# Two-layer graph network: root behind the copies in the middle node stage, and features and skip parts kept as one row

## The edit

ScalarE's root moves to the end of its step. The mixed columns are ordered skips first (96 scalar, 96 vector), then the picked 160; the first mixing matmul therefore writes two pieces of 96 columns (the scalar weights padded with zeros to 192). ScalarE copies them into the tile that holds x2, and the tile is stored as `kept` (x2 and skips, 352 columns) and `mixed` (picked, 160 columns). The last stage loads `kept` alone beside the sums; `to_source_order` loads whole rows of `mixed`.

```diff
@@ between
-        xo, mo = several(U, "x2", [P, D]), several(U, "mixed", [P, MIXED])
+        xo = several(U, "x2", [P, D + MIXED])
...
-                nc.scalar.copy(mo[u][:, :], kps[u % 2][:, 0:MIXED]).then_inc(made, 1)
+                nc.scalar.copy(xo[u][:, D:D + MIXED], kps[u % 2][:, 0:MIXED]).then_inc(made, 1)
 
             def step(b, u, k):
-                if not before(b, 1) and exists(shifted(b, u, k, -1, U)[0], nb):
-                    deviation(*shifted(b, u, k, -1, U))
                 if exists(shifted(b, u, k, 1, U)[0], nb):
                     take_sums(*shifted(b, u, k, 1, U))
                 if not before(b, 3) and exists(shifted(b, u, k, -3, U)[0], nb):
                     take_h(*shifted(b, u, k, -3, U))
                 if not before(b, 4):
                     outputs(*shifted(b, u, k, -4, U))
+                if not before(b, 1) and exists(shifted(b, u, k, -1, U)[0], nb):
+                    deviation(*shifted(b, u, k, -1, U))
...
-                nc.tensor.matmul(kps[v][:, 0:96 + MS], hT[v][0:MS, 0:P], Wn["s1"][0:MS, :], start=True, stop=True)
-                nc.tensor.matmul(kps[v][:, 96 + MS:MIXED], hT[v][0:96, P:2 * P], Wn["v1"][0:96, :], start=True, stop=True)\
+                nc.tensor.matmul(kps[v][:, 0:4 * 96].rearrange("p (a f) -> p a f", a=2)[:, :, 0:96], hT[v][0:MS, 0:P],
+                                 Wn["s1"][0:MS, :].rearrange("k (a f) -> k a f", a=2), start=True, stop=True)
+                nc.tensor.matmul(kps[v][:, 96:96 + 320].rearrange("p (a f) -> p a f", a=2)[:, :, 0:96], hT[v][0:96, P:2 * P],
+                                 Wn["v1"][0:96, :].rearrange("k (a f) -> k a f", a=2), start=True, stop=True)\
                     .then_inc(hmm, 1)
...
-                pool.dma_start(rows(x2, b), xo[u][:, :]).then_inc(stx[u], 16)
-                pool.dma_start(rows(mixed, b), mo[u][:, :]).then_inc(stx[u], 16)
+                pool.dma_start(rows(kept, b), xo[u][:, 0:D + 192]).then_inc(stx[u], 16)
+                pool.dma_start(rows(mixed, b), xo[u][:, D + 192:D + MIXED]).then_inc(stx[u], 16)
@@ after_gnn1
-                sp.dma_start(xs[u][:, :], rows(x2, b)).then_inc(ld[u], 16)
-                sp.dma_start(ks[u][:, 0:MIXED], rows(mixed, b)).then_inc(ld[u], 16)
+                sp.dma_start(xs[u][:, :], rows(kept, b)).then_inc(ld[u], 16)
...
-                nc.vector.tensor_tensor(pre[u % 2][:, :].rearrange("p (a f) -> p a f", a=2),
-                                        ops[u % 2][:, 0:192].rearrange("p (a f) -> p a f", a=2),
-                                        ks[u][:, :].rearrange("p (a f) -> p a f", a=2)[:, :, 0:96], ALU.add).then_inc(pre_ready, 1)
+                nc.vector.tensor_tensor(pre[u % 2][:, :], ops[u % 2][:, 0:192], xs[u][:, D:D + 192], ALU.add).then_inc(pre_ready, 1)
...
-                pe.wait_ge(ld[u], k * 48 + 48)
+                pe.wait_ge(ld[u], k * 32 + 32)
@@ to_source_order
-                        sp.dma_start(node[u][:, h, :], mixed[bass.ds(node0, P), 96:96 + D]).then_inc(in_[u], 16)
+                        sp.dma_start(node[u][:, h, :], mixed[bass.ds(node0, P), :]).then_inc(in_[u], 16)
@@ tensors
-    base, x2, mixed = dram("base", [nb * P, D + 2]), dram("x2", [nb * P, D]), dram("mixed", [nb * P, MIXED])
+    base, kept, mixed = dram("base", [nb * P, D + 2]), dram("kept", [nb * P, D + 192]), dram("mixed", [nb * P, D])
```

More of the change, by code:

```diff
@@ L1110, in prepare_weights @@
         loads.append((Wn["s1"][0:MS, 96:96 + MS], Wd["L1_gnn_W_nl0"][:, :]))
-        for i, m in enumerate(("W_nl1", "W_skip1")):
+        for i, m in enumerate(("W_skip1", "W_nl1")):
             for c in range(3):
@@ L1122, in _ @@
         def _(sp):
-            sp.wait_ge(zeroed, 7)
+            sp.wait_ge(zeroed, 8)
             for to, of in loads:
@@ L1128, in _ @@
         def _(dve):
-            for k in ("v0", "v1", "fc1_1", "fc2_1", "outv_1", "outv_2", "outv_4"):
+            for k in ("s1", "v0", "v1", "fc1_1", "fc2_1", "outv_1", "outv_2", "outv_4"):
                 nc.vector.memset(Wn[k][:, :], 0.0).then_inc(zeroed, 1)
@@ L1157, in _, with between @@
             last.then_inc(mm, 1)
-def between(nc, C, agg, base, Wn, nb, x2, mixed):
+def between(nc, C, agg, base, Wn, nb, kept, mixed):
     U = LONG_UNROLL
@@ L1209, in combine @@
                     dve.wait_ge(stx[u], k * 32)
-                nc.vector.scalar_tensor_tensor(xo[u][:, :], ops[v][:, 0:D], bs[u][:, D:D + 1], bs[u][:, 0:D], ALU.mult, ALU.add)\
+                nc.vector.scalar_tensor_tensor(xo[u][:, 0:D], ops[v][:, 0:D], bs[u][:, D:D + 1], bs[u][:, 0:D], ALU.mult, ALU.add)\
                     .then_inc(first, 1)
                 dve.wait_ge(first, b + 1)
-                nc.vector.scalar_tensor_tensor(xo[u][:, :], ops[v][:, D:2 * D], bs[u][:, D + 1:D + 2], xo[u][:, :],
+                nc.vector.scalar_tensor_tensor(xo[u][:, 0:D], ops[v][:, D:2 * D], bs[u][:, D + 1:D + 2], xo[u][:, 0:D],
                                                ALU.mult, ALU.add).then_inc(x2_ready, 1)
@@ L1228, in stats @@
                 settle(dve, C)
-                nc.vector.bn_stats(st[:, :], xo[u][:, :]).then_inc(stats_ready, 1)
+                nc.vector.bn_stats(st[:, :], xo[u][:, 0:D]).then_inc(stats_ready, 1)
             def norm(b, u, k):
@@ L1235, in norm @@
                     dve.wait_ge(htr, b - 3)
-                nc.vector.tensor_scalar(hs[u % 4][:, :], xo[u][:, :], mv[u % 2][:, 0:1], rs[:, :], ALU.subtract, ALU.mult)\
+                nc.vector.tensor_scalar(hs[u % 4][:, :], xo[u][:, 0:D], mv[u % 2][:, 0:1], rs[:, :], ALU.subtract, ALU.mult)\
                     .then_inc(h_ready, 1)
@@ L1376, in _, with after_gnn1 @@
                 pool.wait_ge(stx[u], 32 * times(u, nb))
-def after_gnn1(nc, C, agg, x2, mixed, Wn, nb, out):
+def after_gnn1(nc, C, agg, kept, Wn, nb, out):
     U = LONG_UNROLL
@@ L1386, in several @@
             return [a.sb(f"{name}{i}", shape) for i in range(n)]
-        ag, xs, ks = several(U, "agg", [P, AGG1]), several(U, "x2", [P, D]), several(U, "mixed", [P, 2 * W_STRIDE])
+        ag, xs = several(U, "agg", [P, AGG1]), several(U, "kept", [P, D + 192])
         mT, pre, sg = several(2, "mT", [P, 3 * P]), several(2, "pre", [P, 192]), several(2, "sg", [P, 96])
@@ L1438, in close @@
                     dve.wait_ge(stx[u], k * 16)
-                nc.vector.tensor_tensor(ot[u][:, :], tm[v][:, :], xs[u][:, :], ALU.add).then_inc(made, 1)
+                nc.vector.tensor_tensor(ot[u][:, :], tm[v][:, :], xs[u][:, 0:D], ALU.add).then_inc(made, 1)
             def step(b, u, k):
@@ L2263, in program @@
         Wn = {k: a.sb(k, [P, n]) for k, n in (("s0", 4 * MS), ("v0", 4 * 96), ("fc1_0", H0), ("fc2_0", WN0), ("ps", 2 * MS),
-                                             ("pv", 2 * MV), ("s1", MS + 96), ("v1", 192), ("fc1_1", P), ("fc2_1", 2 * WN1),
+                                             ("pv", 2 * MV), ("s1", 2 * 96), ("v1", 192), ("fc1_1", P), ("fc2_1", 2 * WN1),
                                              ("outs", 96), ("outv_1", 2 * MV), ("outv_2", 96), ("outv_4", 96), ("share", P))}
@@ L2289, in program @@
         edges_gnn0(nc, C, unsorted, A["ea10T"], turned_a, rec, rec_a, x1, tables[0], ints[0], Wn, ng, agg0)
-        between(nc, C, agg0, base, Wn, nb, x2, mixed)
+        between(nc, C, agg0, base, Wn, nb, kept, mixed)
         to_source_order(nc, C, unsorted, A["feat"], feat_a, rec, rec_a, mixed, tables[0], ints[0], Wn, ng, n_edges, rows_b)
         edges_gnn1(nc, C, rows_b, tables[1], ints[1], ng1, agg1)
-        after_gnn1(nc, C, agg1, x2, mixed, Wn, nb, out)
+        after_gnn1(nc, C, agg1, kept, Wn, nb, out)
 WEIGHTS = ["L0_gnn_" + s for s in ("Ws_sc_a", "Wv_sc_a", "Ws_sc_c", "Wv_sc_c", "Ws_l1_a", "Wv_l1_a", "Ws_l1_c", "Wv_l1_c",
```

## What the kernel has to compute

```python
h = relu(layernorm(x))
x = x + L0(h, ...)                 # layer 0, edges sorted by target
h = relu(layernorm(x))
x = x + L1(h, ...)                 # layer 1:
#   skip_s = s @ W_skip0; skip_v = v @ W_skip1      (skip parts, per node, 192 columns)
#   s = s @ W_nl0;        v = v @ W_nl1             (picked by each edge's dst, 160 columns)
#   agg = segment_sum(products(edge, s[dst], v[dst]), src) / 32
#   out_s = agg_s @ W_out_s + skip_s;  out_v = agg_v @ W_out_v + skip_v
#   silu(scalars), sigmoid(gate) * vectors
```

## The kernel as it stood

| | us |
|---|---|
| three runs, median (lowest to highest) | 7285.48 (7282.8 to 7291.71) |
| profiled execution, its own time | 7279.27 |
| span of its trace | 7277.7 |
| TensorE busy | 6667.0 (92%) |
| VectorE busy | 5888.6 (81%) |
| ScalarE busy | 4701.8 (65%) |
| GpSimd busy | 3699.4 (51%) |
| output copies of the middle stage, first to last start | 3113.3 to 3391.6 |
| additions of the skips in the last stage, first to last start | 7090.6 to 7264.0 |

### One profiled run, no edit

One profiled execution on the slowest core, in us unless ns is written; L12 is line 12 of the kernel. 1 busy time (PEld: TensorE's weight loads), 2 busy tenths in 40 slices (PEclk: granted clock), 3 DMA queues, 4 the chain that ended last, 5 costly groups with the idle time before them and its releaser, 6 DMA issues. The chain is left out here.

```text
span 7277.7 us, 171201 instructions
## 1 busy us (share of the span) xinstructions
PE 6667.0 (92%) x30921; PEld 4581.3 (63%) x30921; DVE 5888.6 (81%) x15736; ACT 4701.8 (65%) x17656; POOL 3699.4 (51%) x4040
## 2 busy tenths in 40 slices
PE   3929899999999999887999999999999799999997
PEld 1306555555555555476888888888888454555557
DVE  5767688888888888644778787777777799999995
ACT  1925577777777777544555555555555699999983
POOL 0004677777777777533777777777777100000002
PEclk8969899999999999898999999999999899999998
DMA  0034333333333333754666666666654588888878
GB/s 22 0 118 111 74 74 77 78 80 81 83 84 86 86 89 88 52 183 150 194 191 188 187 187 186 183 186 179 182 176 127 178 248 246 253 249 252 252 235 273
DMA packets 1119021, 1085.67 MB, mean 149 GB/s; under 512 B 405296, under 2 KB 1026644, under 8 KB 1118252
## 3 DMA queue, kind: packets, MB, share of 16 engines
q1 hardware_dynamic: 924860, 630.50, 32.7%
q0 software_dynamic: 194096, 454.49, 21.0%
HBM read 724.65 MB, written 622.92 MB: 185 GB/s over the span
## 5 line engine op out<-in xcount | busy, mean ns | idle before, releaser
L1602 POOL DMA_INDIRECT edge_gath<-x,edge_src x1760 | 1712.7, 973 | 594.5 <-issue 532.3
L2105 POOL DMA_INDIRECT rows_by_source<-route_row,route_at x1760 | 1712.3, 973 | 573.9 <-issue 527.9
L2233 PE MATMUL edge_a<-edge_row,edge_hot 128*128 128x384 f32 x3904 | 1334.6, 495 | 88.4 <-ACT edge_row L2174 81.4
L2174 ACT ACTIVATE edge_row<-edge_row 128x32 f32<-128x32 f32 x5856 | 1274.0, 308 | 145.5 <-DMA edge_row<-rows_by_source 140.6
L1740 PE MATMUL edge_a<-edge_msg,edge_hot 128*128 128x384 f32 x3520 | 1267.5, 504 | 0.7 <-DVE edge_acc L1677 0.7
L2233 PEld LDWEIGHTS edge_a<-edge_row,edge_hot 128*128 128x128 f32 x3904 | 702.9, 189 | 719.6 <-issue 273.9
L1740 PEld LDWEIGHTS edge_a<-edge_msg,edge_hot 128*128 128x128 f32 x3520 | 639.5, 191 | 704.9 <-issue 355.0
L1633 ACT ACTIVATE edge_msg<-edge_ws,edge_ids 128x64 f32<-128x64 f32 x3520 | 882.8, 336 | 1.1 <-DVE edge_ws L1712 1.1
L1501 POOL DMA_DIRECT2D out<-node_out x98 | 53.0, 540 | 1534.0 <-DVE node_out L1439 1526.7
L2057 PE MATMUL route_w<-all_fc,route_hid 128*128 128x224 f32 x3520 | 744.1, 354 | 0.3
L1756 PEld LDWEIGHTS edge_w<-all_fc,edge_hid 100*128 100x128 f32 x3520 | 601.9, 191 | 150.1 <-ACT edge_hid L1641 36.2
(11 more groups left out here) (275 smaller groups left out, 12287.3 us busy)
## 6 DMA issues: line engine op xcount, KB each, us to landing
edge_row<-rows_by_source SPq DMA_DIRECT2D x488, 650.0 KB
agg<-edge_acc SPq DMA_DIRECT2D x1368, 192.0 KB
route_node<-mixed SPq DMA_DIRECT2D x880, 80.0 KB
route_feat<-in_feat SPq DMA_DIRECT2D x880, 64.0 KB
node_agg<-agg SPq DMA_DIRECT2D x196, 192.0 KB
edge_gath<-x,edge_src POOLq DMA_INDIRECT x1760
rows_by_source<-route_row,route_at POOLq DMA_INDIRECT x1760
mixed<-node_mixed POOLq DMA_DIRECT2D x98, 176.0 KB
```

The source lines that it names most:

```text
L1602: pool.indirect_dma_start(out=gath[u % SLOTS][:, j, :], out_offset=None, in_=x1, in_offset=bass.IndirectOffsetOnAxis(ap=src[u][:, j:j + 1] ...
L2105: pool.indirect_dma_start(out=rows_b, out_offset=bass.IndirectOffsetOnAxis(ap=at[u][:, j:j + 1], axis=0), in_=row[u][:, j, :], in_offset=N ...
L2174: last_ = nc.scalar.activation(triple(u, YSH)[:, j, c, :], row[u][:, j, B_Y:B_Y + MV], ACT.Copy, scale=direction(u, c, c + 1)[:, j, :])
L2233: last_ = nc.tensor.matmul(aps[u][:, 0:AGG1], hot[v][:, j, :], row[u][:, j, B_W2V:WIDE], start=j == 0, stop=j == TILES - 1)
```

## Forecast, written ahead of the run

It took TensorE's idle behind ScalarE's root to cost the middle stage, and transfers to bound the last; 16 + 24 = 40 us gained, predicted 7245 us, range 7222 to 7270, faster 0.84.

## On the chip

| | before | after |
|---|---|---|
| median of the runs, us | 7284.14 (7280.39 to 7291.71, 4 runs) | 7206.43 (7203.14 to 7217.85, 4 runs) |
| span of the trace, us | 7277.7 | 7207.6 |
| middle stage, first to last output copy, us | 278.3 | 241.8 |
| last stage, first to last final addition, us | 171.9 | 130.8 |

The two stages gain 36.5 and 41.1 us, together 77.6. (The two spans differ by only 70.1, because the first edge stage, which the change doesn't touch, took 2315.6 us in one trace and 2325.8 in the other, from its first clearing of a sum to its last store; in the six traces of the experiments it took 2311 to 2318.)

The account below looks back on a forecast made before the run.

Parts of the forecast that it names:

- 16 from the middle stage: Middle stage: with the copies ahead of the root, about 2.70 us a block instead of 2.87; 97 x 0.17 = 16 us gained.
- 24 from the last: Last stage: 24 us gain taken, from 26 us by bytes, with a cap near TensorE's 33 us of waiting.
- The root holds back ScalarE's copy of the sums, and TensorE waits for ScalarE: Middle stage: copy begins only at 3174.39, behind the root at 3174.19; TensorE idles 0.65 us before the next block.
- the late root holds nobody: Middle stage: root wanted only after the next combine; opposite case, it stalls VectorE's chain, about 7300 us, slower 0.05.
- TensorE's own work is 2.65 us a block, and 2.70 with the wider matmul, so 0.17 us of 2.87 can go: Middle stage: block without TensorE's idle falls from 2.87 to about 2.70 us, 16 us over 97 blocks.
- The wider matmul costs 0.05 us a block: Middle stage: first mixing matmul grows from 160 to 192 columns; the neighbouring 192-column pair lasts 0.05 us longer.
- In the last stage transfers bind, since the DMA engines are 0.94 busy at 294 GB/s; so the gain goes by bytes, 15%: Last stage: bytes per block fall from 541 to 459 KB; 15% of the 173 us is 26 us.
- the 26 us: Last stage: gain by bytes, 15% of 173 us, as one of three loads (82 KB) goes.
- TensorE's 33 us of waiting cap the gain: Last stage: TensorE waits 33.2 us in all for the last load, and its own time caps the gain near that.
- The picked part as rows of its own gives nothing: Loading the picked part as its own rows: same 640 B rows to load, nothing counted.

## Afterwards

### Why the prediction was right in direction and too small in size

The kernel became 78 us faster (0.9892, interval 0.988 to 0.9904); 40 were expected, 16 from the middle stage and 24 from the last. Both gains came where they were expected, and each was about twice or nearly twice as large: 36.5 and 41.1 us. The causes, shown by runs: ScalarE's root behind its copies gives the middle stage's gain (with the root alone moved, the stage falls from 278.3 to 236.6 us and the kernel by 36.8; with all but the root's move, the stage stays at 280.8), and one DMA start less per block on SyncE gives the last stage's (with the new rows and loads alone and the root left in front, the stage takes 126.6 us instead of 171.9 and the kernel gains 42.2).

Point by point:

- *The root holds back ScalarE's copy of the sums, and TensorE waits for ScalarE.* Right. ScalarE stood 148.2 us for the variance before and 0.4 after, and TensorE's waits of 20.0 us for ScalarE are gone. That the late root holds nobody was right too: VectorE's reciprocal waits 0.9 us for it in the whole stage.
- *TensorE's own work is 2.65 us a block, and 2.70 with the wider matmul, so 0.17 us of 2.87 can go.* This step failed, by the size of the term. The 2.65 was taken from a block's first start to its last modelled end. When blocks follow one another, the next begins before that end: after the change a block still takes 2.70 us so read (3170.17 to 3172.87), yet the next starts at 3172.70, 2.53 us after the first; over the stage the mean is 241.8/97 = 2.49, with the shorter steps at its end. In the whole stage TensorE was idle for 289.0 - 260.4 = 28.6 us before and 1.9 after, but its busy time fell too, from 260.4 to 250.1 us, for the same matmuls with more columns. Some 1.6 us of that is the clock, which fell at the end of the stage before the change (0.80 in its last 13 us); the rest fits blocks whose ends and starts overlap. So a wait cost the idle time and also that overlap. The Trainium skill ("TensorE: Matmul & The Clock Gate", Step-by-step: what each phase is for) has the drain of one matmul overlapping the next one's fill; this trace agrees as far as its modelled ends go: a block's last matmul ends 0.17 us behind the next block's first start.
- *The wider matmul costs 0.05 us a block.* Right: the stage took 241.8 us in the changed kernel and 236.6 with the root alone moved, 5.2 us over 98 blocks.
- *In the last stage transfers bind, since the DMA engines are 0.94 busy at 294 GB/s; so the gain goes by bytes, 15%.* This step failed outright; the sum came out too small because the cause was another: the time that SyncE takes to start the loads. When the changed kernel moves all bytes of before in two loads, the stage still takes 131.0 us, at 401 GB/s. When a third load of a single 640 B row is added to it, the stage takes 167.0: the bytes are gone as foreseen, three starts are kept, and 4.9 of the 26 us come. That bytes and a start went together in this change made the direction right; that was luck. A third load of 82 KB costs 42 us, whether of 128 rows (173.2 us) or of 32 (172.9). SyncE starts loads 0.52 us apart; three of them and 0.18 us for the step make 1.72 us, 1.78 with the turn of its loop every eighth block, and the block took 1.77 to 1.79. The Trainium skill ("Perfetto Trace Analysis", What "DMA-bound" means) names the sequencer of the issuing engine, its track full of DMA slices, as one of the things that a DMA-bound kernel may be bound on; this trace agrees in that SyncE's starts stand 0.52 us apart with 3.2 us of waits in the stage, but the track was not full: three slices of 0.33 us in 1.72. The Trainium skill holds on the same place that large descriptors are what matters there; here rows of 2560 B in place of 640 B in a third load changed the stage by 0.3 us, and the number of starts mattered.
- *TensorE's 33 us of waiting cap the gain.* Wrong, and passed by 8 us: the stage gained 41.1. Over the whole stage TensorE's idle time fell by 21.2 us (from 29.4 to 8.2), but its busy time fell as well, from 150.6 to 131.8 for the same 1078 matmuls. Fewer waits can do that, where blocks then overlap as in the middle stage, and so can the clock, whose mean over the stage was 0.88 before and 0.92 after; no run separates the two.
- *The picked part as rows of its own gives nothing.* Right: the stage that loads it took 2271.7 us before and 2271.5 after, from the store of its padding to its last indirect store.

What stays open is how much of the last stage's 41 us came by way of TensorE's clock. At full clock the block went from 1.78 us, by SyncE's starts, to 40/(126/4) = 1.27 us (126 VectorE instructions in 40 us, four a block). Over 97 blocks that alone would be 49 us, so the clock isn't needed to explain the gain. Both kernels also had stretches at the lower clock (granted 0.50, 1.2 GHz: 7130 to 7135 us before, 7060 to 7070 after), where TensorE was busy throughout and a block took 2.29 us with three loads as with two, so a block gained nothing there. The mean clock over the stage was 0.82 to 0.88 in the five traces with three loads a block and 0.92 to 0.96 in the three with two, so the clock moved with the number of loads and was not held fixed.

### What to carry to other kernels

A high busy share of the DMA engines doesn't say that bytes bound a stage: lay the issuing engine's starts side by side, and if they follow at a fixed distance without waits, count starts, not bytes, and join loads. (Issuing some of the loads from another engine would be the other way; it was not tried here.) A block's cost in a stream is the distance from start to start; from first start to last end it counts the tail that the next block would hide, so the gain from removing a wait comes out too small, as it did here. In a software pipeline, put the operation that waits longest for its input last in its engine's step, if its result is wanted only in the next step.

### What the runs showed of the hardware

In windows of the last stage with TensorE at or near full clock the DMA share rose by a fifth while the rate rose by nearly a half, from 273 to 401 GB/s: 0.89 at 273 GB/s with a third load of one row, 0.97 at 304 to 306 before the change, 1.03 at 361 after it, 1.06 at 401 with 2048 B rows. So a share of 0.94 did not tell here that the transfers were at their limit. And a load's start on SyncE took 0.33 us with 0.52 us from start to start, for 128 rows of 640 to 2048 B and for 32 rows of 2560 B; one row took 0.25 us.
